# Last layer of a four-layer decoder: the hash experts move out of the loop over tiles and run once over all tokens

### What is the reference?

```python
x = x + _L3_attn_ref(_layernorm(x), ...)
x = x + _L3_xattn_ref(ctx, ctx, _layernorm(x), mask, ...)   # K and V rows gathered at computed places
x = x + _L3_ffn_ref(_layernorm(x), W1, b1, W2, b2)
...
def _L3_ffn_ref(x, W1, b1, W2, b2):      # W1 8x128x512, W2 8x512x128
    h = mod(x[:, :2].sum(axis=1).astype(int32), 8)
    sel = stack([h, mod(h + 1, 8)], axis=1)
    for e in range(8):
        w = any(sel == e, axis=1) / 2
        acc = acc + w[:, None] * (maximum(x @ W1[e] + b1[e], 0) @ W2[e] + b2[e])
```

### Which lines change?

The experts leave `post`; `last_layer` now runs the old block without them (`layers_and_samples`), then the helpers that other layers use already, over all 8 tiles: `normalise`, a new `hash_gates`, `experts` and one store. The weights are loaded at the same place as before.

```diff
 def last_layer(k, out):
+    with Stage(nc) as s:
+        w1 = s.sb("hash_w1", [P, HASHED, HASH_F])
...
+        layers_and_samples(k, [(w1[:], dr["L3_ffn_W1"].rearrange("e d f -> d e f")), ...])
+        gate = s.sb("gate", [P, NT, HASHED])
+        normalise(k)
+        hash_gates(k, gate)
+        experts(k, HASHED, HASH_F, lambda e: w1[:, e, :], lambda e, c: w2[:, e, c, :], ACT.Relu, gate,
+                b1=lambda e, c: b1[:, e, c:c + 1], b2=lambda e: b2[:, e, :])
...
+            sp.dma_start(out[0].rearrange("(t p) d -> p t d", p=P), k.x[:]).then_inc(stored, 16)
+            sp.wait_ge(stored, 16)
...
         @block.sync
-            for t in range(NT):
-                sp.wait_ge(vector_done, by_dve("added", t, HASHED - 1))
-                sp.dma_start(out[0, t * P:(t + 1) * P, :], k.x[:, t, :]).then_inc(stored, 16)
...
         @block.tensor
             def post(t):
...
                 nc.tensor.matmul(k.ps[:, 5, P:2 * P], attT[:], k.wT[n + "Wo"][:], start=True, stop=True).then_inc(tensor_done, 1)
-                pe.wait_ge(vector_done, by_dve("h4", t))
-                nc.tensor.transpose(k.ps[:, 5, 2 * P:3 * P], hp[:, 0, :], k.ident[:]).then_inc(tensor_done, 1)
-                pe.wait_ge(vector_done, by_dve("hT4", t))
-                for e in range(HASHED):
-                    up(e)
-                    if e:
-                        down(e - 1)
-                down(HASHED - 1)
...
         @block.scalar
             def post(t):
                 nc.scalar.activation(score[:], score[:], ACT.Exp).then_inc(scalar_done, 1)
-                root(dev_p, var_p, by_dve("var5", t))
-                for e in range(HASHED):
...
-                        last = nc.scalar.activation(hash_hid[:, e % 2, m, :], k.ps[:, 6 + e % 2, m * P:(m + 1) * P], ACT.Relu,
-                                                    bias=hash_b1[:, e, m:m + 1])
...
         @block.vector
             def post(t):
...
                 o.step(nc.vector.tensor_tensor(mine, mine, bo[:], ALU.add))
-                centre([mine], hp, stats_p, both_p, var_p, dev_p, inv_p, by_act("dev5", t), 1).then_inc(vector_done, 1)
...
-                for e in range(HASHED):
-                    dve.wait_ge(tensor_done, by_pe("narrow", t, e))
-                    nc.vector.scalar_tensor_tensor(out=mine, in0=k.ps[:, 5, 3 * P:4 * P], scalar=gate[:, e:e + 1], in1=mine,
-                                                   op0=ALU.mult, op1=ALU.add).then_inc(vector_done, 1)
-                    dve.wait_ge(vector_done, by_dve("added", t, e))
```

More of the change, by code:

```diff
@@ L3027, in last_tallies @@
         else:
-            for e in ("used", "shifted", "sampled", "sT", "var5", "h4", "hT4"):
+            for e in ("used", "shifted", "sampled", "sT"):
                 by_dve.add(e, n)
-            for e in ("exp", "dev5"):
-                by_act.add(e, n)
-            for e in ("sT", "ao", "hT4"):
+            by_act.add("exp", n)
+            for e in ("sT", "ao"):
                 by_pe.add(e, n)
-            for e in range(HASHED):
-                by_dve.add("added", n, e)
-                by_act.add("relu", n, e)
@@ L3037, in last_tallies, with _ @@
-            for e in range(HASHED):
-                by_pe.add("widen", n, e)
-                if e:
-                    by_pe.add("narrow", n, e - 1)
-            by_pe.add("narrow", n, HASHED - 1)
     return by_pe, by_act, by_dve
 def last_layer(k, out):
+    nc, dr = k.nc, k.dram
+    with Stage(nc) as s:
+        w1 = s.sb("hash_w1", [P, HASHED, HASH_F])
+        w2 = s.sb("hash_w2", [P, HASHED, HASH_F // P, D])
+        b1 = s.sb("hash_b1", [P, HASHED, HASH_F // P])
+        b2 = s.sb("hash_b2", [1, HASHED, D])
+        layers_and_samples(k, [(w1[:], dr["L3_ffn_W1"].rearrange("e d f -> d e f")),
+                               (w2[:], dr["L3_ffn_W2"].rearrange("e (c p) d -> p e c d", p=P)),
+                               (b1[:], dr["L3_ffn_b1"].rearrange("e (c p) -> p e c", p=P)),
+                               (b2[:], dr["L3_ffn_b2"].rearrange("(a e) d -> a e d", a=1))])
+        gate = s.sb("gate", [P, NT, HASHED])
[3 more added lines that the diff above has]
+                b1=lambda e, c: b1[:, e, c:c + 1], b2=lambda e: b2[:, e, :])
+        stored = s.sem("stored")
+        block = s.block()
+        @block.sync
+        def _(sp):
+            sp.dma_start(out[0].rearrange("(t p) d -> p t d", p=P), k.x[:]).then_inc(stored, 16)
+            sp.wait_ge(stored, 16)
@@ new lines, in hash_gates, with _ @@
+def hash_gates(k, gate):
+    nc = k.nc
+    with Stage(nc) as g:
+        a = g.sb("a", [P, NT])
+        b = g.sb("b", [P, NT])
+        c = g.sb("c", [P, NT])
+        sign = g.sb("sign", [P, NT])
+        eq = g.sb("eq", [P, NT, HASHED])
+        order = g.sem("order")
+        block = g.block()
+        @block.vector
+        def _(dve):
+            o = InOrder(dve, order)
+            o.step(nc.vector.tensor_tensor(a[:], k.h[:, :, 0], k.h[:, :, 1], ALU.add))
+            o.step(nc.vector.tensor_scalar(sign[:], a[:], 0.0, None, ALU.is_ge))
+            o.step(nc.vector.tensor_scalar(sign[:], sign[:], 2.0, -1.0, ALU.mult, ALU.add))
+            o.step(nc.vector.tensor_tensor(a[:], a[:], sign[:], ALU.mult))
+            floor(o, nc, b, a, c)
+            o.step(nc.vector.tensor_tensor(a[:], b[:], sign[:], ALU.mult))
+            for first in (True, False):
+                o.step(nc.vector.tensor_scalar(sign[:], a[:], 1.0 / HASHED, None, ALU.mult))
+                floor(o, nc, b, sign, c)
+                o.step(nc.vector.scalar_tensor_tensor(out=a[:], in0=b[:], scalar=-float(HASHED), in1=a[:], op0=ALU.mult, op1=ALU.add))
+                if first:
+                    o.step(nc.vector.tensor_tensor(gate[:], mid(k.iota[:, 0:HASHED], NT), bc(a[:], [P, NT, HASHED]), ALU.is_equal))
+                    o.step(nc.vector.tensor_scalar(a[:], a[:], 1.0, None, ALU.add))
+            o.step(nc.vector.tensor_tensor(eq[:], mid(k.iota[:, 0:HASHED], NT), bc(a[:], [P, NT, HASHED]), ALU.is_equal))
+            o.step(nc.vector.tensor_tensor(gate[:], gate[:], eq[:], ALU.add))
+            o.step(nc.vector.tensor_scalar(gate[:], gate[:], 0.5, None, ALU.mult))
@@ L3047, in last_layer, with layers_and_samples @@
+def layers_and_samples(k, hash_loads):
     nc, dr = k.nc, k.dram
@@ L3072, in last_layer @@
         mask = s.sb("mask", [P, KT], I32)
[L3073 to L3076, removed]
         loads = [(table[:], dr["c_rot16"]), (within[:], dr["c_within"].rearrange("p h n -> p (h n)")),
@@ L3088, in last_layer @@
                  (where[:], dr["c_where"]), (head_row[:], dr["c_head_row"]),
[L3089 to L3093, removed]
+                 (mask[:, 0:full], dr["mask_BxS2_if0"][0, 0:full * P].rearrange("(t p) -> p t", p=P))]
+        loads += hash_loads
         loads += [(w2[:, i], dr["L3_attn_W2"][i].rearrange("(c p) d -> p c d", p=P)) for i in range(LAYERS)]
@@ L3150, in last_layer @@
         attT = s.sb("attT", [P, P])
[L3151 to L3164, removed]
         tensor_done = s.sem("tensor_done")
@@ L3171, in last_layer @@
         gathered = [s.sem(f"gathered{i}") for i in range(4)]
-        stored = s.sem("stored")
         block = s.block()
@@ L3190, in _ @@
                                                  bass.IndirectOffsetOnAxis(ap=index[:, t, j:j + 1], axis=0)).then_inc(gathered[t % 4], 16)
-        @block.sync
-        def _(sp):
-            for t in range(NT):
-                sp.wait_ge(vector_done, by_dve("added", t, HASHED - 1))
-                sp.dma_start(out[0, t * P:(t + 1) * P, :], k.x[:, t, :]).then_inc(stored, 16)
-            sp.wait_ge(stored, 16 * NT)
         @block.tensor
@@ L3275, in post @@
             def post(t):
[L3276 to L3292, removed]
                 pe.wait_ge(vector_done, by_dve("sampled", t))
@@ L3339, in post @@
                 nc.scalar.activation(score[:], score[:], ACT.Exp).then_inc(scalar_done, 1)
-                root(dev_p, var_p, by_dve("var5", t))
[L3341 to L3345, removed]
-                        last = nc.scalar.activation(hash_hid[:, e % 2, m, :], k.ps[:, 6 + e % 2, m * P:(m + 1) * P], ACT.Relu,
-                                                    bias=hash_b1[:, e, m:m + 1])
-                    last.then_inc(scalar_done, 1)
             act.wait_ge(loaded, n_loads)
```

### Where does the old version spend its time?

The page is one execution under the profiler, slowest core; times in us unless marked ns, Lnnn a source line. Parts: engine busy times, 40 slices in busy tenths (PEclk is TensorE's granted clock), DMA queues, the critical chain, the costliest instruction groups (busy, mean ns, idle before and its releaser), DMA issues. The chain is left out here.

```text
span 6690.5 us, 85981 instructions
## 1 busy us (share of the span) xinstructions
PE 4558.4 (68%) x32752; PEld 1806.1 (27%) x32752; DVE 3719.9 (56%) x8303; ACT 2700.4 (40%) x4930; POOL 753.0 (11%) x949
## 2 busy tenths in 40 slices
PE   5866999533799999999737999997764040524326
PEld 1233444322122222222431222222443030313225
DVE  5444666555877777774349989894343030412314
ACT  1322666233366666666214777787101010101103
POOL 1100000001000000000020000000002627161350
PEclk5567999767799999999867999999865555555557
DMA  0020000033000000000030010000040000000000
GB/s 12 0 48 18 10 14 9 14 146 106 1 11 11 11 11 10 3 10 1 6 96 1 11 22 11 11 11 10 24 130 5 11 4 12 2 11 4 7 10 3
DMA packets 105806, 142.42 MB, mean 21 GB/s; under 512 B 41998, under 2 KB 82029, under 8 KB 102512
## 3 DMA queue, kind: packets, MB, share of 16 engines
q1 hardware_dynamic: 65742, 118.14, 6.7%
q0 software_dynamic: 20480, 10.53, 1.0%
q10 hardware_dynamic: 19178, 8.34, 0.5%
HBM read 103.79 MB, written 33.14 MB: 20 GB/s over the span
## 5 line engine op out<-in xcount | busy, mean ns | idle before, releaser
L1855 ACT ACTIVATE probs<-ps 128x512 f32<-128x512 f32 x3264 | 1734.3, 598 | 762.8 <-PE ps L1800 762.6
L1890 DVE CUSTOM_DVE_ANT_0 junk<-ps,mask 128x512 bf16<-128x512 f32 (+1 forms) x1664 | 1049.2, 678 | 380.1 <-PE ps L1762 364.0
L1885 DVE TENSOR_REDUCE maxima<-ps 128x2 f32<-128x1024 f32 (+1 forms) x832 | 956.6, 1200 | 128.2 <-PE ps L1762 121.9
L1816 PE MATMUL ps<-probs,vstack 128*9 128x512 f32 x6528 | 872.6, 596 | 0.4 <-ACT probs L1855 0.4
L1800 PE MATMUL ps<-qturned,kturned 52*128 52x512 bf16 x3264 | 793.4, 386 | 83.5 <-ACT probs L1855 64.5
L1762 PE MATMUL ps<-kturned,qturned 49*128 49x512 bf16 (+1 forms) x3328 | 704.6, 392 | 139.4 <-DMA kturned<-ends_row 56.3
L3189 POOL DMA_INDIRECT line<-table,index x640 | 609.5, 952 | 1204.9 <-DVE index L3460 580.5
L1793 PE MATMUL ps<-maskT,lower 128*128 128x512 fp8e5 x1632 | 562.5, 387 | 63.6 <-ACT probs L1855 15.1
L1800 PEld LDWEIGHTS ps<-qturned,kturned 52*128 52x128 bf16 x3264 | 196.2, 93 | 791.8 <-ACT probs L1855 462.1
L1762 PEld LDWEIGHTS ps<-kturned,qturned 49*128 49x128 bf16 x3328 | 166.3, 95 | 520.9 <-issue 234.5
L3513 DVE SCALAR_TENSOR_TENSOR x_sb<-ps,gate,x_sb 128x128 f32<-128x128 f32 x64 | 22.5, 351 | 499.4 <-DMA rows<-in_ctx 349.7
(11 more groups left out here) (731 smaller groups left out, 5569.0 us busy)
## 6 DMA issues: line engine op xcount, KB each, us to landing
raw<-in_mask_BxSxS_if SPq DMA_DIRECT2D x8, 3202.0 KB, 13.2
kturned<-keys_parts SPq DMA_DIRECT2D x192, 102.0 KB
table<-lines SPq DMA_DIRECT2D x51, 256.0 KB, 2.3
line<-table,index POOLq DMA_INDIRECT x640
keys_parts<-parts SPq DMA_DIRECT2D x24, 384.0 KB, 2.5
values_heads<-vall SPq DMA_DIRECT2D x2, 3672.0 KB, 10.7
vstack<-values_heads SPq DMA_DIRECT2D x16, 459.0 KB, 16.8
lose<-in_mask_SxS_bc SPq DMA_DIRECT2D x32, 128.0 KB
```

Source lines behind the costliest of these rows:

```text
L1816: last = nc.tensor.matmul(k.ps[at:at + HD + 1, 3, :], vstack[:, p % 2, a, t, :], probs[:, (h * KT + t) % slots, a, :], start=(t < 2), stop ...
L1855: nc.scalar.activation(probs[:, u % slots, a, :], k.ps[:, (2 * u + a) % 3, :], ACT.Exp, scale=(1.0 if maskT is None else 1.0 / STEP8)).the ...
L1885: nc.vector.tensor_reduce(dst, ring(e).rearrange("p (a n) -> p a n", a=2)[:, :, 0:hi - lo], AX.X, ALU.max).then_inc(ring_free[at % 2], 1)
L1890: nc.vector.tensor_tensor_reduce(junk[:, at % 2, a * BANK:a * BANK + hi - lo], ring(e)[:, a * BANK:a * BANK + hi - lo], mask8[:, 4 * b + m ...
```

### What were the times without the change?

| | before |
|---|---|
| median of 3 runs | 6687.87 us |
| profiled execution, its own time | 6692.29 us |
| span of its profile | 6690.5 us |
| granted TensorE clock, mean | 0.79 |
| TensorE busy | 4558.4 us (68%) |
| VectorE busy | 3719.9 us (56%) |
| ScalarE busy | 2700.4 us (40%) |
| GpSimd busy | 753.0 us (11%), of which 609.5 us are the 640 gathers |

### What did the forecast say?

It took the stretch as bound by gathers of sampled lines and their hold-up of other engines. Gathers and last attention to 6410, then 17 + 151 + 5 + 4 us, gave a span of about 6587, 104 us less: 6584 us, range 6535 to 6625.

### Did it help?

Faster: a run takes 1.6% less time than it did.

| | before | after |
|---|---|---|
| median | 6683.59 us (4 runs, 6675.5 to 6690.6) | 6581.94 us (4 runs, 6576.97 to 6612.01) |
| ratio | | 0.9837, 95% interval 0.9803 to 0.9871 |
| profiled execution, its own time | 6692.29 us | 6582.06 us |
| span of its profile | 6690.5 us | 6579.2 us |
| first post starts | 5826.26 | 5816.70 |

The kernel became faster by 101.7 us on the medians, which is 1.5%; the ratio in the table, 0.9837, puts it at 1.6%. (The median before has one more launch in it than the 6687.87 us given ahead of the prediction.) From the first post to the end of the span it lost 864.2 - 762.5 = 101.7 us as well; the 9.6 us by which the first post came earlier in the profiled execution lie in code that the change does not touch.

What follows compares the result with a forecast made beforehand.

Steps and rivals of the forecast that it cites:

- The last chain ends 87 us earlier: Last chain, after gathers 4 and 5 run back to back from about 5830 to 6030: ends near 6183, 87 us earlier.
- The gathers for tiles 6 and 7 run back to back to about 6388: GpSimd after the last chain: gathers 6 and 7 without a break, 201 us, to about 6388.
- 8 us of landing and restart: After the last gather: about 8 us for landing and restart, before 6410.
- 14 of attention to 6410: After the last gather: only the sampled attention of tile 7 follows, 14 us, up to 6410.
- 17 us for barriers, layer norm and gates: After the last attention: barriers, layer norm and gates, formerly hidden under the gathers, paid in the open, 17 us.
- 151 for the experts: End of the last layer: eight batched experts in the open, 8 x (6.8 + 12.1) = 151 us.
- 5 at the low clock: In the tail after the last attention: 5 us at the low clock.
- 4 at the end: After the experts: 4 us for the store and the end of the kernel.
- The strongest way to slower: Batched experts: TensorE stays at 0.55 of its clock, they take twice 151 us, time 6735 us; slower given 0.04.

### Why was the prediction right?

The prediction was 6584 us; 6581.94 us was measured. The path that it gave is the one that the kernel after takes, and no term is off by more than 10 us. That the sum came within 3 us is in part luck: two terms were about 16 us too small together and two about 14 us too large, so that from the first post to the end 760.7 us were forecast and 762.5 measured.

- **The last chain ends 87 us earlier, because the gathers for tiles 4 and 5 run back to back and no expert remnant precedes it.** The post of tile 2 (its sampled attention), the end of this chain, started at 6182.92 instead of 6269.92, just 87.0 us. But 9.6 us of that were there at the first post, in code that the change does not touch; counted from it the gain is 77 us. The chain took 160.0 us after the gathers had ended, where the sum left it 153: the exact 87 is luck.
- **The gathers for tiles 6 and 7 run back to back to about 6388.** The last one was issued at 6393.57 and over at 6394.5. These two took 6 to 7 us longer than the sum had, since some gathers took 2.25 us instead of 0.95.
- **Then the experts stand in the open: 8 us of landing and restart and 14 of attention to 6410, 17 us for barriers, layer norm and gates, 151 for the experts, 5 at the low clock, 4 at the end.** Measured: the last attention began 1.4 us after the last gather and was done at 6409, so landing and restart took far less than 8 us; layer norm and gates took 11 us instead of 17, the experts with their slow start 156, as forecast, and the span ended at 6579.2 instead of 6587.
- **The strongest way to slower, TensorE at about 0.55 of its clock through the experts.** The granted clock was 0.99 there. TensorE had 1.27 us of work in the 164 us from 6240 to 6404, granted 0.50 (1.2 GHz), and from 6420 to 6440, the first 20 us of dense matmuls, it was granted 0.89 on average, so most of them at 2.4 GHz.

The main cause of the 102 us is the place of the experts, and the second is their form. With the experts moved behind all posts but kept tile by tile, the kernel took 6628 us, 58 us less than the 6686 us of the kernel before on the same chip; batching them took it to 6582, another 46. Counted from the first post the shares are 61 and 41 us. The place pays in this way: GpSimd needs 100 us to gather for a tile, and the last gather came 104 us sooner, since the gathers for tiles 5 and 7 no longer waited 33.5 us each for expert work to get out of the way, and GpSimd's wait across the last chain fell from 208.9 to 163.8 us. The tail after the last gather stayed at 183 and 186 us, though it now holds all eight tiles' experts instead of those of the last four and a part of a fifth. That is where the batched form works: tile by tile the same experts made a tail of 227 us.

The prediction priced the batched experts well, but never said what tile-wise ones would cost in the same place. An estimate made later did, 194 us for eight tiles, and so put the worth of batching at 23 us instead of 41; the eight tiles took 210 us. The missed term goes with the clock: the first three tiles took 24.4 us each, as estimated, the last five 27.3, with stretches at a granted clock of 0.53. TensorE stopped for layer norm and gates in every tile; why the clock fell lower in the last five is not shown. The expert work itself gained nothing from wide matmuls: 64 times 2.39 us, the steady pace tile by tile, is 153 us, against 156 batched.

The new order is not better in itself; it is better because of how the gathers were issued. With GpSimd made to wait after every 8 gathers until they had landed, the new kernel took 6223 us and the old one 6162, in one launch each and on two chips, on which the kernel before took 6686 and 6690 us. With this, expert work gets on beneath the gathers, and to leave it there is the better order. With only 4 of the 80 gathers per tile left, the change was worth 37 us from the first post on, about what the form gives.

What the gathers hold up can be followed one step further, and then stays open. The longest wait in the last chain of the kernel after reads like this (PE is TensorE, DVE VectorE, ACT ScalarE):

```profile
5918.64 0.18 PE L3263 MATMUL ps<-vs,prod 128*128 128x16 f32 x1 [2.62 <-issue]
...
6006.86 0.42 DVE L3394 COPY y<-ps 128x256 f32<-128x256 f32 x1 [98.38 <-DMA rows<-in_ctx]
...
6008.23 0.17 DVE L3398 TENSOR_SCALAR red<-red 128x16 f32<-128x16 f32 x1
6008.44 0.21 ACT L3314 ACTIVATE dev_h<-red 128x16 f32<-128x16 f32 x1 [147.27 <-issue]
```

The releasers named here mislead. ScalarE's 147.27 us ended with `red`, which VectorE had finished 0.04 us before. VectorE in turn was waiting for TensorE's products: the last of these is recorded 88.0 us earlier, but the signal that they were done, on the semaphore that the code waits for, stands in the trace at 6006.83, just ahead of VectorE's start. The same wait took 98.4 us in each of the three chains that run under unbroken gathers, and ended with TensorE's signal each time. So it is TensorE that is late, and the others wait for it. The sampled attention, with 3 recorded matmuls to a tile, ran every 13.11 us under the same gathers while VectorE worked through 128x1280 operands, which speaks against VectorE's access to its data as the limit.

Whether TensorE is late with its instructions, its products or its signals is not shown. Transfers of instructions are a candidate: in each of the three chains a packet of 16 KB moved on an instruction queue about 2 us before TensorE's work thinned out (5132.1, 5482.9 and 5861.6). Against them stands that no wait ended with a packet: in the last chain none moved between 5861.6 and 6065.8. The Trainium skill, "Runtime: NRT & Kernel Launch", section "Instruction fetch mechanics", says that an engine's instructions come in blocks of 16 KiB by a DMA queue of its own and that this is mostly hidden. The size agrees on one of the two queues (251 packets, 4.11 MB); whether the transfers were hidden here, no run shows, as none took the instruction transfers by themselves.

### What carries over to other kernels?

A long unbroken run of indirect DMAs held up work that goes through TensorE and back, at a DMA share of 0.08: look for idle time put down to "issue" or to a DMA long done while GpSimd is issuing, and find in the code what the engine waits for. First break the run, here by waiting for every 8 to land, which cost 1.3 us a time and took 359 us off the new order and 529 off the old (one launch each); only then decide where the other work goes, since the better order can change. When work is moved out of a loop over tiles, count what its small serial steps cost per tile, and the time that it spends at the low clock, and not only its matmuls.

### What did the runs show of the hardware?

- Under unbroken gathers (one per 1.25 us) a chain of small operations took 347.9 us (5116.6 to 5464.5) in the kernel after. With pauses after 8 gathers it took 185 us (5113.4 to 5298.5), and with 4 gathers per tile 178 us.
- Under the same gathers TensorE's signal for one group of small matmuls came 88.0 us after the last of them is recorded, in each of three chains.
- A gather that GpSimd issued just as VectorE began a 128x1280 product took 2.25 us instead of 0.95 (at 6196.09 beside the product at 6196.03), and the two gathers after it 1.22 us each. Five such places in the kernel after, against two gathers of 2.07 us in the kernel before, make up the 7.1 us by which its gathers took longer.
- Tile-wise experts, busy 186 of 210 us, were granted 0.85 of the clock on average with stretches at 0.53 (1.2 GHz); batched ones, busy 153 of 156 us, were granted 0.99.
